# A decoder layer: attention's products as three rounded products of halves, packed words in two copies, and another order at the feed-forward end

### What is the reference?

```python
# x: (2, 256, 512) float32, ctx_4096: (2, 512, 512) float32
x = layernorm(x + mamba(x))                        # 800 us of the kernel, hardly touched
# cross attention, one head of 512
fn = rmsnorm(ctx_4096, fn_w)
Q = rmsnorm(x @ Wq.T + bq, qn_w)
K = rmsnorm(fn @ Wk.T + bk, kn_w)
x = layernorm(x + softmax(Q @ K.T / sqrt(512)) @ fn)
# feed-forward with 4-bit weights: eight packed in a word along the rows
w = sc[g_idx] * (((qw >> 4 * (row % 8)) & 15) - (zq[g_idx] + 1))     # (512, 2752) and (1376, 512)
inter = x @ w_gu
x = layernorm(x + (silu(inter[..., :1376]) * inter[..., 1376:]) @ w_d)
```

### What was edited?

Attention's three products per token tile become three rounded products each, in `row_product`: eight matmuls with the high part of the stationary operand, then four with its low part. High parts are written by ScalarE, low parts by VectorE (queries' input, queries, exponentials) or GpSimd (features, second batch's keys). The query weights are split inside the scan's loop, as two more steps of its weights, and the first batch's keys at the scan's end; four buffers of the scan are lent to the stage behind it. The packed words of the first feed-forward weights are loaded in two copies, each partition holds the words of four rows, and each shift is made in four parts with another amount. The one-hot tables of the second weights are made in four separate places. In the last feed-forward tiles the weights are unpacked and split earlier, the last two output products run by token tile, and ScalarE normalizes three of the four output tiles.

```diff
@@ mamba's main_loop: sync, scalar, vector
+            load_w(GROUPS, 0)
+            load_w(GROUPS, 1)
...
-            sp.wait_ge(S["ex"], 4 * 8 * GROUPS)
-            sp.dma_start(csb[:, 0], dram["wq_t"]).then_inc(S["ld_q"], 16)
-            sp.wait_ge(S["ld_q"], 16)
...
             steps(act, step)
+            act.wait_ge(S["x_mm"], 8 * GROUPS)
+            for kt in range(KT):
+                nc.scalar.activation(x_hi[:, kt, :], t["k_t"][:, kt, 0:CTX], ACT.Copy).then_inc(S["k_hi"], 1)
...
             steps(dve, step)
+            for kt in range(KT):
+                dve.wait_ge(S["k_hi"], kt + 1)
+                nc.vector.tensor_tensor(x_lo[:, kt, :], t["k_t"][:, kt, 0:CTX], x_hi[:, kt, :].bitcast(F32),
+                                        ALU.subtract)
             take_sums(GROUPS - 1)
@@ attend_and_feed: sync, tensor
             for n in range(3):
-                for kt in range(KT):
-                    for base in (0, FF):
-                        cols = slice(base + cuts[n], base + cuts[n + 1])
-                        sp.dma_start(q_gu[:, kt, cols], replicated(dram["q_gu"][16 * kt:16 * kt + 16, cols]))\
-                            .then_inc(ld_q[min(n, 1)], 16)
+                for base in (0, FF):
+                    cols = slice(base + cuts[n], base + cuts[n + 1])
+                    sp.dma_start(q_gu[:, cols], replicated(dram["q_gu"][:, cols], 2)).then_inc(ld_q[min(n, 1)], 16)
...
+            def row_product(out, l_hi, l_lo, lo_ready, r_hi, r_lo):
+
+                for kt in range(KT):
+                    nc.tensor.matmul(out, l_hi[:, kt, :], r_hi[kt], start=(kt == 0), stop=False)
+                    nc.tensor.matmul(out, l_hi[:, kt, :], r_lo[kt], start=False, stop=False)
+                pe.wait_ge(*lo_ready)
+                for kt in range(KT):
+                    ins = nc.tensor.matmul(out, l_lo[:, kt, :], r_hi[kt], start=False, stop=(kt == KT - 1))
+                return ins
...
-                for kt in range(KT):
-                    ins = nc.tensor.matmul(bank_row[:], src_t[:, t % 2, kt, :], wq[:, kt, :], start=(kt == 0),
-                                           stop=(kt == KT - 1))
-                ins.then_inc(S["proj"], 1)
+                row_product(bank_row[:], src_hi[:, t % 2], src_lo[:, t % 2], (S["src_lo"], t + 1), wq_hi, wq_lo)\
+                    .then_inc(S["proj"], 1)
...
-                gather_down(f)
-                if f >= 1:
-                    down(f - 1).then_inc(S["dn_in"], 1)
+                if f < NF - 1:
+                    gather_down(f)
+                    if f >= 1:
+                        down(f - 1).then_inc(S["dn_in"], 1)
                 if f + 2 < NF:
                     gather_part(2 * f + 4)
-            down(NF - 1)
+                if f == NF - 2:
+                    gather_down(NF - 1)
+            down(NF - 2, (0, 1, 2))
+            down(NF - 1, (0, 1, 2))
+            down(NF - 2, (3,))
+            down(NF - 1, (3,))
@@ attend_and_feed: scalar, vector, gpsimd
+            def split_high(*which):
+                for i in which:
+                    full, hi, lo = halved(i)
+                    if i == 2 * KT:
+                        act.wait_ge(S["proj"], TT)
+                    nc.scalar.activation(hi, full, ACT.Copy).then_inc(S["s_hi"], 1)
...
+            def normalize_out(tt):
+                act.wait_ge(S["o_nm"], tt + 1)
+                nc.scalar.activation(x[:, tt, :], x[:, tt, :], ACT.Identity, bias=o_nm[:, tt, :],
+                                     scale=o_rln[:, tt:tt + 1]).then_inc(S["out_act"], 1)
...
+            def low_half(out, bank, hi, ready, done, t):
+                dve.wait_ge(S[ready], t + 1)
+                flat = lambda half: half[:, t % 2].rearrange("p a b -> p (a b)")
+                nc.vector.tensor_tensor(flat(out), bank[:], flat(hi).bitcast(F32), ALU.subtract).then_inc(S[done], 1)
...
-                nc.vector.tensor_scalar(at(nib), q_gu[:, :, lo:lo + m], shift[:], 15, ALU.logical_shift_right,
-                                        ALU.bitwise_and).then_inc(S["nib"], 1)
-                dve.wait_ge(S["nib"], i + 1)
+                for kt in range(KT):
+                    nc.vector.tensor_scalar(nib[:, kt * P:kt * P + m], q_gu[:, lo:lo + m], shift_gu[:, kt:kt + 1], 15,
+                                            ALU.logical_shift_right, ALU.bitwise_and).then_inc(S["nib"], 1)
+                dve.wait_ge(S["nib"], KT * i + KT)
...
+            def split_low(*which):
+                for i in which:
+                    full, hi, lo = halved(i)
+                    pool.wait_ge(S["s_hi"], i + 1)
+                    nc.gpsimd.tensor_tensor(lo, full, hi.bitcast(F32), ALU.subtract).then_inc(S["s_lo"], 1)
...
+            query_root = lambda t: root(S["rq"], (S["msq"], t + 1), rq, msq[:, t:t + 1], t)
...
+            split_low(0, 1)
+            query_root(0)
+            split_low(2)
+            query_root(1)
+            split_low(3, 4, 5)
+            query_root(2)
+            split_low(6, 7)
+            row_root(0)
+            query_root(3)
```

More of the change, by code:

```diff
@@ L49, in mamba @@
     sbk = lambda name, shape, dt=F32: keep.enter_context(nc.sbuf_tensor(name, shape, dt))
-    x_hi = sbk("x_hi", [P, KT, TOK], F32R)
-    x_lo = sbk("x_lo", [P, KT, TOK], F32R)
+    x_hi, x_lo, w_hi, w_lo = halves
     ones2 = sbk("ones2", [P, 2])
@@ L995, in step @@
                 ahead = isinstance(g, int) and p == 0
-                if A and not ahead and not (isinstance(g, int) and g == GROUPS - 1 and j == 7):
+                if A and not ahead:
                     halve(*((g, j + 1) if j < 7 else (g + 1, 0)))
+                if isinstance(g, int) and g == GROUPS and j == 0:
+                    halve(g, 1)
                 if A:
@@ L1126, in root_in, with replicated, one_hot, attend_and_feed @@
     nc.gpsimd.tensor_tensor(ln["rln"][:, t, :], ln["var"][:, t, :], neg_half[:, 0:1], ALU.pow).then_inc(s["rln"], 1)
[L1129 to L1145, removed]
+def replicated(rows, times):
+    return rows.unsqueeze(1).broadcast_to([rows.shape[0], times, rows.shape[1]])
+def one_hot(nc, dve, done, idx, at, hot, group, groups, n):
+    reach(dve, done, n)
+    if n == 0:
+        ins = nc.vector.tensor_scalar(at, idx, 0.0, float(groups), ALU.is_lt, ALU.mult)
+    elif n == 1:
+        ins = nc.vector.tensor_tensor(at, idx, at, ALU.add)
+    elif n == 2:
+        ins = nc.vector.tensor_scalar(at, at, 0.0, float(groups - 1), ALU.max, ALU.min)
+    else:
+        ins = nc.vector.tensor_scalar(hot, at, group, None, ALU.is_equal)
+    ins.then_inc(done, 1)
+def attend_and_feed(nc, ctx, dram, x, feat, k_t, ident, neg_half, banks, rstd, csb, halves, ln, ln_s):
     sem = lambda name: ctx.enter_context(nc.semaphore("a_" + name))
@@ L1163, in attend_and_feed @@
     ssum, rsum = sb("ssum", [P, TT]), sb("rsum", [P, TT])
[L1164 to L1168, removed]
+    xt_hi, xt_lo, wide_hi, wide_lo = halves
+    late_hi, late_lo = sb("late_hi", [P, KT, CTX], F32R), sb("late_lo", [P, KT, CTX], F32R)
+    q_gu = sb("q_gu", [P, 2 * FF], U32)
     late_dn = sb("late_dn", [P, NF - 8, HID], U32)
     shift = sb("shift", [P, 1], U32)
+    shift_gu = sb("shift_gu", [P, KT], U32)
     tab_gu = sb("tab_gu", [36, 2 * FF], BF16)
@@ L1270, in score @@
                 reach(pe, S["ex"], t)
[L1271 to L1275, removed]
+                if t == 2:
+                    pe.wait_ge(S["s_lo"], 2 * KT)
+                row_product(bank_sco[:], q_hi[:, t % 2], q_lo[:, t % 2], (S["q_lo"], t + 1), key_hi[t // 2],
+                            key_lo[t // 2]).then_inc(S["sco"], 1)
             def transpose_exponential(t):
                 pe.wait_ge(S["ex"], t + 1)
-                reach(pe, S["ex_t"], t)
+                reach(pe, S["ex_lo"], t)
                 for kt in range(KT):
@@ L1339, in down @@
                     pe.wait_ge(S[name], f + 1)
-                for tt in range(TT):
+                for tt in tts:
                     at = slice(tt * P, tt * P + P)
@@ L1451, in _ @@
             square(1)
+            split_high(4, 5)
             exponential(0)
@@ L1457, in _ @@
             exponential(1)
-            high_part(0)
+            square(3)
+            split_high(8, 9)
             keep_query(2)
             keep_exponential(1)
-            square(3)
+            split_high(10, 11)
             exponential(2)
-            high_part(1)
             keep_query(3)
+            high_part(0)
             keep_exponential(2)
             keep_y(0)
+            high_part(1)
             exponential(3)
+            keep_exponential(3)
             high_part(2)
-            keep_exponential(3)
             keep_y(1)
@@ L1483, in _ @@
                 nc.scalar.activation(h_hi[0:m, b, :], h[0:m, b, :], ACT.Copy).then_inc(S["h_hi"], 1)
-                act.wait_ge(S["dn_w"], f + 1)
-                nc.scalar.activation(w_hi[0:m, b, :], w_dn[0:m, b, :], ACT.Copy).then_inc(S["w_hi"], 1)
+                if f < NF - 1:
```

(34 more changed lines are left out.)

200 lines of the change are left out of this document (128 added, 72 removed).

### What does the profiler show before the change?

One profiled execution on the slowest core, in us unless ns is written; L12 is line 12 of the kernel. 1 busy time (PEld: TensorE's weight loads), 2 busy tenths in 40 slices (PEclk: granted clock), 3 DMA queues, 4 the chain that ended last, 5 costly groups with the idle time before them and its releaser, 6 DMA issues. The chain is left out here.

```text
span 992.4 us, 16602 instructions
## 1 busy us (share of the span) xinstructions
PE 940.5 (95%) x4830; PEld 708.6 (71%) x4830; DVE 799.8 (81%) x1113; ACT 593.6 (60%) x1176; POOL 320.6 (32%) x281
## 2 busy tenths in 40 slices
PE   6899789999999999999999999999999889889995
PEld 5787667777777777777777777777777644566663
DVE  5898588889888888988988898898888655577675
ACT  6766477767776776777677677667666412223321
POOL 1331114333323324224224224324224311145543
PEclk9999899999999999999999999999999979989998
DMA  8641245453453453443453453443443173300001
GB/s 279 217 129 31 86 153 166 147 169 131 148 170 127 148 169 127 149 168 127 146 170 128 146 170 127 156 160 127 159 160 117 54 188 79 114 1 1 1 1 43
DMA packets 101478, 126.26 MB, mean 127 GB/s; under 512 B 8535, under 2 KB 76671, under 8 KB 101181
## 3 DMA queue, kind: packets, MB, share of 16 engines
q1 hardware_dynamic: 101437, 125.75, 39.4%
HBM read 124.29 MB, written 1.44 MB: 127 GB/s over the span
## 5 line engine op out<-in xcount | busy, mean ns | idle before, releaser
L41 PE MATMUL bank<-x_hi,m_w_hi 128*128 128x512 f32 x580 | 234.4, 404 | 15.8 <-DVE x_lo L449 8.3
L646 DVE SCALAR_TENSOR_TENSOR m_v<-bank,conv_w,m_v 128x510 f32<-128x510 f32 (+2 forms) x240 | 178.8, 746 | 77.9 <-ACT m_v L911 58.3
L41 PE MATMUL bank<-x_lo,m_w_hi 128*128 128x512 f32 x580 | 231.9, 400 | 0.0
L41 PE MATMUL bank<-x_hi,m_w_lo 128*128 128x512 f32 x580 | 231.5, 399 | 0.0
L1061 POOL TENSOR_TENSOR m_o_lo<-m_raw_o,m_o_hi 128x512 fp32r<-128x512 f32 x64 | 81.9, 1280 | 422.3 <-DVE m_y_lo L1010 415.5
L41 PEld LDWEIGHTS bank<-x_hi,m_w_hi 128*128 128x128 f32 x580 | 110.4, 190 | 42.8 <-DVE x_lo L449 8.3
L867 ACT ACTIVATE m_ex<-csb,ncs_tok 128x256 f32<-128x256 f32 x256 | 127.7, 499 | 9.7 <-DVE m_sc L939 9.0
L41 PEld LDWEIGHTS bank<-x_hi,m_w_lo 128*128 128x128 f32 x580 | 110.6, 191 | 27.1
L41 PEld LDWEIGHTS bank<-x_lo,m_w_hi 128*128 128x128 f32 x580 | 110.8, 191 | 25.7
L939 DVE TENSOR_TENSOR m_sc<-m_ex,cb 128x1536 f32<-128x1536 f32 x64 | 112.4, 1757 | 4.4 <-ACT m_ex L869 4.4
L41 PE MATMUL bank<-m_o_hi,m_y_hi 128*128 128x512 f32 x256 | 107.0, 418 | 0.5 <-DVE m_y_lo L1010 0.5
(11 more groups left out here) (192 smaller groups left out, 1600.1 us busy)
## 6 DMA issues: line engine op xcount, KB each, us to landing
raw_main<-in_w_main SPq DMA_DIRECT2D x64, 512.0 KB, 5.8
csb<-cs_rows SPq DMA_DIRECT2D x64, 512.0 KB, 3.8
csb<-cs_rows SPq DMA_DIRECT2D x64, 256.0 KB, 5.2
m_raw_o<-in_w_out SPq DMA_DIRECT2D x64, 256.0 KB, 5.9
raw<-in_w_side SPq DMA_DIRECT2D x17, 256.0 KB, 3.9
xt<-in_ctx_t SPq DMA_DIRECT2D x8, 256.0 KB, 4.1
a_q_gu<-in_q_gu SPq DMA_DIRECT2D x8, 256.0 KB, 5.5
k_t<-in_q_dn SPq DMA_DIRECT2D x8, 256.0 KB
```

The costliest lines, as they stand in the source:

```text
L41: ins = nc.tensor.matmul(out, w, x, start=first and n == 0, stop=last and n == len(pairs) - 1, skip_group_check=extra)
L646: return nc.vector.scalar_tensor_tensor(out=v3[:, :, k:], in0=p3[:, :, 0:SEQ - k], scalar=w, in1=v3[:, :, k:], op0=ALU.mult, op1=ALU.add)
```

### How long did it take before?

| | before |
|---|---|
| median of 3 runs | 994.44 us |
| profiled execution, its own time | 994.15 us |
| its span | 992.4 us |
| TensorE (PE) busy | 940.5 us, 95% |
| VectorE (DVE) busy | 799.8 us, 81% |
| ScalarE (ACT) busy | 593.6 us, 60% |
| GpSimd (POOL) busy | 320.6 us, 32% |

### What did the forecast say?

TensorE was taken as the engine that is short in attention. The terms 9 - 5 - 1 - 1.5 + 3 gave about 4.5 us saved, plus 2 for the one-hot: 988 us, range 979 to 998.

### Did it help?

New time over old: 0.9952, so close to no change.

The changed kernel took 988.39 us (median of 5 runs, 987.31 to 989.5) against 994.43 us before: a ratio of 0.9952, 95% interval 0.9938 to 0.9967. The profiled execution took 987.31 us, its span is 985.5 us, 6.9 us less.

What follows compares the result with a forecast made beforehand.

Steps and rivals of the forecast that it cites:

- the twelve products: Attention: three row products for each of four token tiles, rounded instead of plain float32, save about 9 us, 12 at most.
- making the halves: Attention: twelve more subtractions on GpSimd (15 us) and twelve on VectorE (8 us) put 5 us of the saving back.
- the spread one-hot: One-hot tables made in four places: 2 us saved.
- the 2.84 forecast: Attention: one product as twelve rounded matmuls takes 2.84 us, from 36 such matmuls taking 8.52 us in the feed-forward stage.
- The mechanism named for the give-back: Attention: more GpSimd work stretches VectorE operations, and the queries' square roots queue between GpSimd's subtractions; within the 5 us.
- The four shifts: Feed-forward loop: each shift becomes four, some 0.2 us more for each of 22, mostly in slack; 1 to 2 us lost.
- The scan's end: End of the scan: two more splits of weights and four of keys cost 1 us.
- The feed-forward end: After the last up product: making the last weights' halves earlier and normalizing on ScalarE gives about 3 us.

### Why was the prediction right in its time and wrong in its reasons?

It said 988 us, and the kernel took 988.39 us, but two large errors cancelled, and that is luck.

**The main cause of the measured gain was not in it.** The scan, 660 us that the prediction left alone, became 6.0 us shorter (663.7 to 657.7 us between its first and last step). The change lends four of the scan's buffers to the later stages and so puts two of them, the high and low halves of the weights, at other addresses: there they leave the same remainder by 256 as the inputs' halves that TensorE multiplies them with. With the kernel before and these two buffers moved, and no other edit, 987.04 us were measured; with the changed kernel and 32 bytes of unused space in front of them, 994.68 us, which is the time of before. The prediction had no term for these 64 steps: it priced attention, the scan's end and the feed-forward part, and took a change of where a buffer lies for no change at all.

**Attention's products: less saved than forecast, and all of it lost.** The step was that the twelve products save TensorE 9 us, that making the halves gives 5 back, and that the spread one-hot adds 2: 6 us gained. The stage went from 72.0 to 72.7 us. TensorE's busy time in it did fall by 8.7 us, from 64.3 to 55.6 us, but the twelve products are 6.2 us of that (46.3 to 40.1 us, added up from the timeline without the waits in them). One took 2.86 us up to the next one's start, for the 2.84 forecast; the first, and one more in the middle of the stage, ran partly at the lower clock and took 4.49 and 4.43 us. The other 2.5 us lie in matmuls that the change leaves as they were. The granted clock of the stage was 0.90 before and 0.93 after, which fits, though no run separates it; with plain float32 products and the one-hot spread alone the clock was 0.95 and TensorE busy for 61.3 us.

What was given back is about 10 us and not 5: TensorE's idle time in the stage rose from 7.7 to 17.1 us, and it was 6.6 us in the kernel before with the one-hot spread alone. (Up to 2.4 us of this lie at the passage from the scan, a wait that varied among kernels with plain products too.) That kernel's attention took 67.9 us in its trace (about 70 us by the 2.0 us that its median gained), so the halves as such made the stage 3 to 5 us longer. The mechanism named for the give-back was there, its size was not. GpSimd's twelve subtractions for low halves kept VectorE's operations on the same memory waiting: the query scaling took 751 ns before, 1752 ns after, and 752 ns with these subtractions cut to two of 512 columns. With them cut attention fell to 68.6 us, and with VectorE's own twelve low halves cut instead to 71.1 us: 4.1 and 1.6 us, 5.7 us of the 10 if they add up. The rest was not taken apart by a run. The trace names a part of it: TensorE waited 6.0 us for the low halves of the queries, of these 3.25 us for that of the third, because VectorE scales the fourth query first, and that scaling waits for its square root on GpSimd. After this stand the granted clock was at 1.2 GHz for 3.5 us. TensorE, busy for 89% of this stage before, was so for 77% after: a saving on it stopped being worth its length.

The Trainium skill, in "SBUF — State Buffer", section "SBUF: two separate sides", says that VectorE and GpSimd share a pair of ports of the memory as an exclusive lock: whichever starts first has it for its whole instruction and the other is blocked, where the VectorE operation is in a two-port mode, or has two inputs in that memory and the GpSimd operation reads it too. The traces agree: the scaling has two such inputs and went from 751 to 1752 ns, while the addition beside it, with one input in a bank, stayed at 688 ns.

**The four shifts** that replace one shift of packed words were put at 1 to 2 us in the loop, as 0.2 us more for each of 22, mostly in slack. The loop took 1.1 us longer, and with one shift in place of four it took 2.0 us less than with four (107.4 against 109.4 us). The size was right, the reason only in part. Four quarters that nothing holds up take 0.9 us where one shift took 0.48 us, 0.4 us more and not 0.2. And one group of four in each step took 2.8 us, because GpSimd's subtractions held it up at two of its quarters. They are not in slack but on VectorE's path to the next gather of scales, for which TensorE waited 7.0 us in nine steps; with one shift that wait is gone, and the one for the second weights, 5.5 us in nine steps, is there in its place, as it was before the change.

**The scan's end**, put at 1 us for the extra splits, took 1.4 us. **The feed-forward end**, put at 3 us, gave 3.1 us in the changed kernel and 3.0 us (17.4 to 14.4 us) by itself on the kernel with moved buffers. **The spread one-hot**, put at 2 us, gave 2.0 us by itself by the medians (992.89 to 990.86 us), and 4.1 us in the traced stage, where the granted clock was higher as well.

The sum as it was: scan and what lies before it -7.0, scan's end +1.4, attention +0.7, loop +1.1, end -3.1, that is -6.9 us. The time was right because 6 us in the scan, which the prediction had not put in, stood in for 6 us that attention did not give.

### What carries over to other kernels?

When a change moves or lends a buffer, look at the long stage that only reads it: in a loop bound by TensorE, 5 to 6 ns a matmul were 6 us of the kernel, and one run with a pad of unused bytes tells. Before moving work off the engine that is short, add up what the others get and look at which memory they touch: 8.7 us less on TensorE came with 16 us more on VectorE and 17 us more on GpSimd here, and the stage was no shorter. Try the parts of a bundle apart: with attention's products and the shifts left as they were, with the earlier end and the spread one-hot, and with the buffers placed for common remainders and multiples of 64 bytes, this kernel took 975.8 us. And compare one stage of two traces only with an eye on the granted clock: attention with unchanged code took 70.4 to 72.0 us here.

### What did the runs show of the hardware that was not expected?

A stream of rounded 128x512 matmuls, each with its own weights and TensorE never waiting at a granted clock of 1.00 (2.4 GHz), ran at 232 to 233 ns a matmul where the addresses of stationary and moving operand left the same remainder by 256 (128 and 128 twice, 192 and 192 once) and at 237 to 238 ns where they did not (224, 0 and 0 against 128, 224 against 192), in seven kernels that do the same in this loop. A common remainder by 512 was not needed (130176 against 74624 leave 128 and 384, 232.6 ns), and one by 128 was not enough (130048 and 91136 against 74624 all leave 0, 237.3 and 236.8 ns). The lower part of the memory did not bring the faster pace either (91136). Plain float32 products showed no such effect: with their operands moved to a common remainder their records kept 604 and 605 ns.

A row of another engine's operation can grow without any wait showing: VectorE's query scaling counted as 1752 ns busy where 752 ns are work. So VectorE's 58.1 us busy in attention after are partly standing: with GpSimd's twelve subtractions cut down it was 51.1 us, with the same VectorE instructions. And an operation cut into four can be held up more than once: a shift of 128x512 words beside GpSimd's subtractions took 1547 ns, and four of 128x128 took 2.76 us, held up at the first and at the second.
